# New turn tables for a sixteen-layer network that runs two samples at once on one core

## The edit

The four strings are replaced; the late counts (1 for GpSimd, 2 for ScalarE and TensorE, 4 for VectorE), the lengths of the strings and every turn's instructions stay the same. The new strings come from a list scheduling of the turns with durations of this kernel, in which the rights (which slot goes first) were shifted at random by small amounts per engine, slot and layer.

```diff
@@ -78,32 +78,32 @@
 
 TURNS = {
     "gpsimd": (1,
-        "0010011010001010110011011101000000010111111110100000000111111110011001000001000111111110100000000111"
-        "111110001110100110100110010100111000101011010101100101"),
+        "0010011010010011101001011101000001000111111110100000000111111110011000100010000111111110100000000111"
+        "111110001110100110100110010100111000101011100101100101"),
     "scalar": (2,
-        "1001011100100100000010100010111111101001010101110101000010100001011011111010100101011101010110010101"
-        "1100000000001101111110100101010111010100001010000101101111101010010101110101000101000000000000011110"
-        "0101011111111111000000000111011110111011100010001000100011001100110111101000111011000000000000111110"
-        "0101011111111111000000000111011110111011100010001000100011001100110111101000111011000000000000111110"
-        "0101011111111111000000000111111011110111010110100000000000010000111001010111111111110000000001110111"
-        "10101111101110100100110110010110100101"),
+        "1001011100100100001100000101110111110100100101111001000011000010111001111101001001011110010110001011"
+        "1100000000101101011110100101010111010100001100000101110111101010010101110101000101000000000000011111"
+        "1111111111110000000010110010010111101111010000000000100001001011111010001111010000000000001111111100"
+        "1010101111111111100000000101111011011011011001001001001100110011001101110100011010000000000001111111"
+        "0100111111111110000000010011111101111110010110100000100000000000111010010111111111110000000001110111"
+        "10101111101110100111000110010110100101"),
     "tensor": (2,
-        "0011110000010100000101010010111001100110010010101101100110101101011101010001010001010110100100110101"
-        "0100101101100110101101011101101101110010000100000011011001001101010010101101100110101101011101010001"
-        "0100010101101001001101010100101101100110101101011101100110010000000110000010010110101101100110110101"
-        "1001011101010101001010001001000000001100000100010010010100100110110010011011011101111111011101111111"
-        "0111110110010000011000001001011010110110011011010110010111010101010010100010010000000011000001000100"
-        "1001010010011011001001101101110111111101110111111101111101100100000110000010010110101101100110011101"
-        "1011101011010111110101001100100100000000001001011010110110011011010110010111010111011011110010101010"
-        "0110101100101011100100110101"),
+        "0011110000010100011001000101110100101010101001011011010010101110101101010001100010101110010010101010"
+        "1001011011010010101110101101101101110000001010001011010100100110010010101101100110101101011101010001"
+        "1000010101110100100110010100101101100110101101011101100110010000011000100010110011110101010110101100"
+        "1010010111010111001001000000000000000000000010000100000100010010101101111111111011011111111110111011"
+        "1100111011001100100001100010101101011011001100011101101101010101000101001100100010000011001000100110"
+        "1001001101100100110110010011011011101111101101111101110110011000100011000101001101011101010101100110"
+        "0111110101111010110101001100100100000000001001011010110110011001110110010111010111011011110010101011"
+        "1001010100101011100100110101"),
     "vector": (4,
-        "0000010100011110011101011001010100101011011001100101010011000011000110111111001000111000110111000111"
-        "1010101000010010111100100011100011011100011110100010101110110101010010010011000001100011111100100011"
-        "1000110111000111101010100001001011110010001110001101110001111010001010000101100010010011000010100000"
-        "0000111111111111001011111111100000101101011010011011010010100010100010100100110000101000000000111111"
-        "1111110010111111111000001011010110100110110100101001001000101001001100001010000000001111111111110010"
-        "1111111110000111010111000110001101000100010000001010000000001111111111110010111111111000001110011001"
-        "01010000111110100011011001111001011001110101000110110100"),
+        "0000010100011110110110101100110010010110110110010010010011011000011011001111001001011001101101000111"
+        "1010110000101000111100100101100110110100011110100010101110101010100100100101001011011000111100100011"
+        "1000110111000111101011000010010011110010001110001101110001111010001010000101110010001101001010011100"
+        "1111101011000000111111111100000010110011010000101011000110001101000010001100100001100000000011111111"
+        "1101111001101111111100000011101110101101011010010010000100010010100110110001000000000111111111110101"
+        "0111111110001011010111000110001101000100010000001010000000001111111111110010111111111000001110011001"
+        "01010000111110111000110101110100010101110101000110110100"),
 }
```

## What the kernel has to compute

```python
x = x + _L0_attn_a_ref(_layernorm(x, axis=-1), ...)   # differential attention and a small MLP
x = x + _L0_ffn_ref(_layernorm(x, axis=-1), ...)      # local attention and a gated MLP
x = x + _L0_attn_b_ref(_layernorm(x, axis=-1), ...)   # recurrence over the tokens
x = x + _L0_ffn_ref(_layernorm(x, axis=-1), ...)
x = x + _L1_attn_a_ref(_layernorm(x, axis=-1), ...)   # attention, 16 heads
x = x + _L1_ffn_ref(_layernorm(x, axis=-1), ...)      # eight experts, one chosen per token
x = x + _L1_attn_b_ref(_layernorm(x, axis=-1), ...)
x = x + _L1_ffn_ref(_layernorm(x, axis=-1), ...)
x = x + _L2_attn_a_ref(_layernorm(x, axis=-1), ...)   # causal differential attention
x = x + _L2_ffn_ref(_layernorm(x, axis=-1), ...)      # ternary-weight MLP
x = x + _L2_attn_b_ref(_layernorm(x, axis=-1), ...)
x = x + _L2_ffn_ref(_layernorm(x, axis=-1), ...)
x = x + _L3_attn_a_ref(_layernorm(x, axis=-1), ...)
x = x + _L3_ffn_ref(_layernorm(x, axis=-1), ...)
x = x + _L3_attn_b_ref(_layernorm(x, axis=-1), ...)
x = x + _L3_ffn_ref(_layernorm(x, axis=-1), ...)
```

## Where the time went without the edit

| quantity | value |
|---|---|
| time, median of 3 runs | 8066.61 us (8058.74 to 8071.73) |
| the profiled execution: time, span | 8068.1 us, 8066.3 us |
| its mean granted TensorE clock | 0.832 |
| TensorE matmul busy | 5410.1 us (67%), 40706 instructions |
| VectorE busy | 4893.0 us (61%), 10032 instructions |
| ScalarE busy | 2702.8 us (34%), 4372 instructions |
| GpSimd busy | 1740.8 us (22%), 2062 instructions |
| chain that ended last, by engine | PE 49%, DVE 33%, ACT 9%, POOL 5%, issue 4% |

### Profiler output for the unedited kernel

How to read it: one execution, slowest core, us unless ns; L and a number is a source line. 1 busy time by engine, 2 the same in 40 slices (tenths; PEclk the granted TensorE clock), 3 DMA queues, 4 the chain that set the end, 5 groups by cost and what they waited for, 6 DMA issues and landing times.

```text
span 8066.3 us, 101530 instructions
## 1 busy us (share of the span) xinstructions
PE 5410.1 (67%) x40706; PEld 3666.8 (45%) x40706; DVE 4893.0 (61%) x10032; ACT 2702.8 (34%) x4372; POOL 1740.8 (22%) x2062
## 2 busy tenths in 40 slices
PE   1778637786377864678647786377864778646876
PEld 0446324564245642456424554245542455424554
DVE  5774567645676456764567645775457754577545
ACT  0334313343133431334313343133431334313343
POOL 3220142201421014210142101421014210142101
PEclk9899768997689976899768988689976898868988
DMA  2000000000000000000000000000000000000000
GB/s 79 1 1 1 1 2 1 1 1 1 2 1 1 1 2 2 1 1 1 1 2 1 1 1 1 2 1 1 1 1 2 1 1 1 3 1 1 1 1 2
DMA packets 20232, 26.40 MB, mean 3 GB/s; under 512 B 4400, under 2 KB 16560, under 8 KB 19504
## 3 DMA queue, kind: packets, MB, share of 16 engines
q1 hardware_dynamic: 19760, 19.90, 0.7%
HBM read 17.80 MB, written 2.10 MB: 2 GB/s over the span
## 4 chain that ended last, share of the span: by engine, by line
PE 49%; DVE 33%; ACT 9%; POOL 5%; issue 4%; SPq 0%; DMA 0%; DVEq 0%; POOLq 0%; ACTq 0%
PE psum L423 6%; PE psum L1464 6%; PE psum L1482 5%; DVE maxima L900 5%; PE psum L1088 4%; PE psum L1119 3%; PE psum L1009 3%; PE psum L1052 3%; POOL rstd L383 2%; PE psum L405 2%; DVE arena L1245 2%; ACT arena L696 2%; PE psum L803 2%; DVE arena L474 2%; PE psum L742 1%
## 5 line engine op out<-in xcount | busy, mean ns | idle before, releaser
L382 POOL TENSOR_SCALAR rstd<-mv 128x2 f32<-128x2 f32 (+3 forms) x496 | 105.1, 212 | 5413.9 <-DVE mv L369 3595.1
L405 PE MATMUL psum<-ident,tok 128*128 128x128 f32 x416 | 110.6, 357 | 906.0 <-DVE tok L512 511.1
L696 ACT ACTIVATE arena<-psum 128x1024 f32<-128x1024 f32 (+1 forms) x512 | 497.1, 971 | 467.9 <-PE psum L827 467.8
L900 DVE TENSOR_REDUCE maxima<-psum 128x4 f32<-128x1024 f32 (+1 forms) x512 | 569.3, 1150 | 54.5 <-PE psum L776 51.4
L1245 DVE RECIPROCAL arena<-psum 128x256 f32<-128x256 f32 x256 | 449.6, 1756 | 194.6 <-PE psum L1088 190.9
L1464 PE MATMUL psum<-arena,L1f_w 128*128 128x256 f32 x2048 | 526.1, 382 | 0.0
L1482 PE MATMUL psum<-arena,L1f_w 128*128 128x256 f32 x2048 | 522.2, 379 | 0.0
L1009 PE MATMUL psum<-L0f_wqkv,arena 128*128 128x512 f32 x768 | 451.0, 708 | 89.6 <-DVE arena L1218 63.4
L383 POOL TENSOR_TENSOR rstd<-rstd,minus_half 128x2 f32<-128x2 f32 (+3 forms) x528 | 496.5, 940 | 44.2 <-POOL rstd L382 0.2
L405 PEld LDWEIGHTS psum<-ident,tok 128*128 128x128 f32 x416 | 55.8, 171 | 990.2 <-DVE tok L512 522.3
L1503 ACT ACTIVATE arena<-psum 128x512 f32<-128x512 f32 x512 | 305.5, 597 | 552.9 <-PE psum L1482 552.7
(11 more groups left out here) (374 smaller groups left out, 12768.5 us busy)
## 6 DMA issues: line engine op xcount, KB each, us to landing
L1f_w<-in_L1f_w SPq DMA_DIRECT2D x2, 2048.0 KB, 10.6
tok<-in_x SPq DMA_DIRECT2D x16, 128.0 KB, 2.2
out<-resid SPq DMA_DIRECT2D x16, 128.0 KB, 1.8
L0f_wqkv<-in_L0f_wqkv SPq DMA_DIRECT2D x2, 768.0 KB, 5.5
L3b_dec<-in_L3b_dec SPq DMA_DIRECT2D x1, 768.0 KB, 8.0
L0f_w<-in_L0f_w SPq DMA_DIRECT2D x2, 341.0 KB, 5.9
L0a_w<-in_L0a_w SPq DMA_DIRECT2D x2, 256.0 KB, 2.8
L0f_wo<-in_L0f_wo SPq DMA_DIRECT2D x2, 256.0 KB, 5.9
```

The lines of the kernel that those rows point to most:

```text
L405: last = pe.transpose(psum[s][:, b * BANK + i * P:b * BANK + (i + 1) * P], src(s, i), w["ident"][:])
L696: act.activation(p, src, ACT.Exp, scale=a.scale).then_inc(*sig("exp_done", s).up())
L900: dve.tensor_reduce(maxima[s][:, at:at + 4].rearrange("p (i h) -> p h i", h=2), psum[s][:, first * BANK:(first + 2) * BANK].rearrange("p ( ...
```

## A guess before measuring

The prediction took each sample's dependency chain, and how well the other sample fills its gaps, as the bound. Recovering 4.6 us a round, 37 us in eight, from 8066.6 gives about 8030 us, range 7935 to 8135 us.

## On the chip

The edit saved 1.7% of the run time.

The new strings take 7929.97 us (median of 4 runs, 7920.85 to 7934.58) against 8068.07 us before (4 runs): 138.1 us less, ratio 0.9829, 95% interval 0.9812 to 0.9846. That is 17.3 us a round on the mean of eight.

A forecast was written before the change was run, and what follows sets the result against it.

The forecast's parts named there:

- no engine's total bounds the time: Over the span TensorE is busy 67% and VectorE 61%; each sample's dependency chain and how the other fills its gaps bound it.
- two open places: 2330 to 2430 us, VectorE open 29.8 us; 2830 to 2880 us, TensorE open 16.2 us: 46.0 us a round.
- about a tenth: Share of the 46.0 us that shorter runs recover: 4.6 us a round, 37 us in eight rounds.
- The range: Predicted time of the whole kernel: 7935 to 8135 us around 8030 us.
- shorter runs of turns in the early layers: Early layers: runs of three and four turns are cut into shorter ones, expected to recover 4.6 us a round.
- The feared loss: Second expert layer alternates more evenly, leaving later TensorE work missing: 67 us, about 8134 us; slower by over 0.2%: 0.34.

## Afterwards

### Why the prediction was right in its direction and wrong in its size

The main cause. Every instruction is the one it was; the kernel got 138.1 us faster (8068.07 to 7929.97 us) because of two stretches of each round. There an engine no longer has at the head of its queue a turn that waits, or a long one, while the other sample's turn stands ready behind it; this was read at single places of the traces. In the second of the two, about 4 of 10 us come with a higher clock of TensorE that the new order meets. With only the recurrent layer and the second local attention (the early stretch) in the new order, 62 places of the strings, the kernel is 97.6 us faster; with only the level-2 causal attention and its ternary layer (the late stretch), 86 places, 68.7 us; with the old order put back in both, 16.6 us of the gain are left, so the two carry 1.50 of the 1.71 per cent.

That no engine's total bounds the time and that waits decide: right in the main. In the early stretch VectorE works 142.2 us before and 143.1 after on the mean of seven rounds, while the stretch goes from 201.7 to 189.9 us.

Where the gain would come: right. The prediction named two open places, 150 us of a round in which the busier engine stood idle for 46.0; most of them lies in the two stretches above.

How much: this step failed. The prediction took "about a tenth" of those 46.0 us, 4.6 us a round or 37 us in all, and had no row for that share. The two stretches, which are longer than the open places, gave back 11.8 and 10.2 us on the mean of seven rounds, 22.0 us a round, near half of the 46.0. The range began 5 us above the measured time. Two things were left out.

First, a wait at a queue's head is paid on other engines too: with 20 places swapped in one inner layer, a product of the other sample starts 1.31 us behind the transposes that feed it instead of 2.95, and VectorE's wait for what it feeds falls from 1.80 to 0.27 us; those 20 places alone measured 30.2 us in eight rounds.

Second, only idle time was counted as open, but in the level-2 attention busy time fell more. With that stretch alone in the new order and the same matmuls in it, TensorE's busy time there falls by 6.2 us a round (75.4 to 69.2) and its idle time by 3.1 (22.0 to 18.9), and sixteen equal products take 0.86 us there instead of 1.51, at a granted clock of 1.00 instead of 0.50. At one and the same clock of 0.84 the old and the new order take 93.60 and 87.67 us, where the old order mostly has 0.76 or less and 97.9 us: about 5.9 us are the order's and 4.3 the clock's. The better clock comes with the order: 12 of 14 rounds with the new order in this stretch have 0.84 or 0.85, and 23 of 28 with the old one 0.74 to 0.76. Why was not isolated. The Trainium skill (TensorE: Matmul & The Clock Gate, What's actually happening) says that the gate follows how busy TensorE has been recently; the rows fit that in so far as nothing but the order of the same matmuls changed, though no run here shows which idle time decides it.

The reason given, shorter runs of turns in the early layers: true in part. The runs were shortened in the first two layers too (42 of VectorE's first 100 places differ), and these take 1.3 us a round more (283.7 and 285.0). One long turn counts more than the length of runs: slot 1's 6.4 us turn of the recurrence stood ahead of slot 0's 0.59 us normalisation, which opens its next layer. Turned round alone, with the recurrence's other swaps, this gives 16.8 us and no more, for in the next layer's old order VectorE idles 3.02 us at a new place and still 4.23 us at an old one, against 1.57 us and nothing when that layer is reordered too. With the next layer's order to match it is 97.6 us.

The feared loss came in part, and not by the way that was feared. The prediction's way to slower was that the second expert layer, with more even turns, leaves TensorE idle later, for up to 67 us in eight rounds. The stretch with both expert layers takes 228.8 us before and 227.8 after on the mean of seven rounds. The six layers behind the late stretch do take longer, 187.1 and 191.3 us, 4.1 us a round. But TensorE idles there hardly more than it did (64.1 and 64.8 us); it is busy longer, 123.1 and 126.5 us, at a granted clock of 0.79 to 0.83 before and 0.76 to 0.80 after. With the new order everywhere but in the two stretches these layers take 189.3 us, so about half of the loss comes with the strings outside of the stretches; what made it was not isolated further.

What stays open: 50.6 of the early stretch's 97.6 us lie in swaps that were tried only together with the rest, the clock's share of the late stretch is an estimate from single rounds, why the clock differs is not known, and the two stretches without the rest were not run in one kernel, so how much each takes from the other isn't known.

### What to carry to other kernels

When independent samples share in-order queues, look in the timeline for a head-of-queue wait with the other sample's ready turn behind it, and for a short turn that opens a layer behind a long one: here 148 of 2076 places held most of 1.7%. Change all engines' orders together and as far as the next layer, since the next layer in its old order can give the gain back (16.8 us for the recurrence alone, 97.6 with the layer behind it). Time parts of a schedule in the whole, for their gains overlap: 2.28% by parts was 1.71% together. And read more than one round: the last six layers, 0.4 us longer in the one that was read, were 4.1 us longer on the mean of seven.

### What the hardware showed that was not expected

The granted clock of a stretch is not a property of its matmuls: in one and the same kernel the level-2 attention had 0.76 in its third round and 0.82 in its sixth, and took 97.90 and 94.15 us. So an engine's busy time can fall with the same work: TensorE's 76.25 us there were 70.09 us in the other round, with 677 matmuls in both.
